# Two experts searched first in the token layout, the other six behind expert 0's layers

**Profiler page.** The page is one execution under the profiler, slowest core; times in us unless marked ns, Lnnn a source line. Parts: engine busy times, 40 slices in busy tenths (PEclk is TensorE's granted clock), DMA queues, the critical chain, the costliest instruction groups (busy, mean ns, idle before and its releaser), DMA issues. The chain is left out here.

```text
span 968.7 us, 16373 instructions
## 1 busy us (share of the span) xinstructions
PE 833.4 (86%) x6051; PEld 451.2 (47%) x6051; DVE 647.4 (67%) x1449; ACT 469.9 (49%) x633; POOL 316.7 (33%) x511
## 2 busy tenths in 40 slices
PE   6788899899999989999988999872039999999996
PEld 4443344345444444544434534341026667766664
DVE  7877868858688777597875777445876545444441
ACT  2565666764766765567766567632502211122210
POOL 3651433331424512434422212220034334433222
PEclk9899999999999999999999999995559999999998
DMA  4000000000100020200002100204912444341211
GB/s 153 23 1 23 1 23 1 2 2 17 50 23 1 2 89 1 67 1 2 1 8 83 45 1 2 89 23 137 345 35 57 109 126 124 61 106 22 22 22 23
DMA packets 34851, 46.51 MB, mean 48 GB/s; under 512 B 2184, under 2 KB 30928, under 8 KB 34640
## 3 DMA queue, kind: packets, MB, share of 16 engines
q1 hardware_dynamic: 28624, 36.89, 11.5%
q0 software_dynamic: 6144, 8.52, 5.4%
HBM read 32.69 MB, written 12.72 MB: 47 GB/s over the span
## 5 line engine op out<-in xcount | busy, mean ns | idle before, releaser
L960 ACT ACTIVATE p_buf<-ps 128x1024 f32<-128x1024 f32 x288 | 279.5, 1024 | 151.4 <-PE ps L416 134.6
L788 POOL TENSOR_SCALAR_AFFINE_SELECT p_buf<-p_buf 128x512 f32<-128x512 f32 x128 | 97.0, 782 | 303.6 <-ACT p_buf L960 215.2
L446 PE MATMUL ps<-p_buf,vv 128*17 128x512 f32 (+3 forms) x1664 | 154.0, 471 | 3.9 <-DVE p_buf L1320 3.9
L416 PE MATMUL ps<-qx,kd 32*128 32x512 f32 (+3 forms) x1280 | 135.4, 516 | 15.6 <-ACT p_buf L960 12.4
L2185 ACT ACTIVATE h_t<-ps,b_t 128x512 f32<-128x512 f32 x64 | 44.0, 687 | 202.6 <-PE ps L2106 202.6
L2106 PE MATMUL ps<-tok_t,w_sb 128*128 128x512 f32 x256 | 114.0, 604 | 0.0
L2116 PE MATMUL ps<-w_sb,h_t 128*128 128x256 f32 x512 | 112.5, 381 | 0.8 <-ACT h_t L2185 0.8
L2116 PEld LDWEIGHTS ps<-w_sb,h_t 128*128 128x128 f32 x512 | 96.8, 190 | 15.1 <-ACT h_t L2185 1.6
L1320 DVE SCALAR_TENSOR_TENSOR p_buf<-ps,p_buf 128x1024 f32<-128x1024 f32 x64 | 78.2, 1222 | 36.3 <-ACT p_buf L960 18.5
L416 PEld LDWEIGHTS ps<-qx,kd 32*128 32x128 f32 x1280 | 57.2, 190 | 83.4 <-issue 80.2
L359 PE MATMUL ps<-w_t,h_t 128*128 128x512 f32 (+1 forms) x224 | 78.5, 495 | 6.5 <-ACT p_buf L960 3.2
(11 more groups left out here) (320 smaller groups left out, 1239.4 us busy)
## 6 DMA issues: line engine op xcount, KB each, us to landing
w_sb<-in_L_ffn_w_dram SPq DMA_DIRECT2D x16, 1024.0 KB, 9.0
h_table<-xr SPq DMA_DIRECT2D x3, 1056.0 KB, 4.7
x_in<-in_L_attn_x_dram SPq DMA_DIRECT2D x6, 512.0 KB, 4.0
out_dram<-xr SPq DMA_DIRECT2D x3, 1024.0 KB, 5.2
xr<-in_L_attn_x_dram SPq DMA_DIRECT2D x3, 1024.0 KB, 5.6
h_table<-xr SPq DMA_DIRECT2D x2, 528.0 KB, 3.2
xr<-in_L_attn_x_dram SPq DMA_DIRECT2D x2, 512.0 KB, 5.1
p_buf<-in_L_wmod_dram SPq DMA_DIRECT2D x1, 1024.0 KB, 8.4
```

The costliest lines, as they stand in the source:

```text
L416: m = pe.matmul(o, key, qx[r, par, t0:t0 + w], start=True, stop=not run)
L446: m = pe.matmul(ps[32 * h:32 * h + HD + 1, 6, o:o + w], vv[:, (gi // NG) % 2, i, HG * (gi % NG) + h, :], p_of(gi, u)[:, h, lo:lo + w], sta ...
L788: m = pool.affine_select(p, p, [[0, HG], [1, P]], ALU.is_ge, 0.0, base=0, channel_multiplier=-1)
L960: act.activation(p_of(gi, u)[:, 2 * a:2 * a + 2, :], buf(w), ACT.Exp, scale=0.25).then_inc(free_of(w)[0], 1)
```

**Old kernel.**

- time, median of 3 runs: 970.11 us (969.04 to 972.59)
- span of the profiled execution: 968.7 us
- PE busy: 833.4 us (86%)
- DVE busy: 647.4 us (67%)
- ACT busy: 469.9 us (49%)
- POOL busy: 316.7 us (33%)
- PE busy in 690 to 705 us: 1.92 of 15.00 us, granted clock 0.50
- PE busy in 745 to 755 us: 10.00 of 10.00 us, granted clock 1.00

**Reference program.**

```python
# x: (4, 1024, 256); E = 8 experts, K = 512 tokens for each
mod = (silu(c) @ wmod).reshape(4, 6, 1, -1)
sa, ca, ga, sb, cb, gb = mod[:, 0], ..., mod[:, 5]
h = layernorm(x) * (1 + ca) + sa
x = x + ga * attention(h)          # 16 heads of 16, top-k of features and keys
h = layernorm(x) * (1 + cb) + sb
scores = softmax(h @ router_w + router_b)       # (4096, 8)
G, idx = top_k(scores.T, 512)                   # each expert picks 512 tokens
toks = h[idx]
h1 = relu(einsum('ekh,ehf->ekf', toks, w1) + b1)    # 256 -> 1024
eo = einsum('ekf,efh->ekh', h1, w2) + b2            # 1024 -> 256
y = zeros.at[idx].add(eo * G)
return x + gb * y
```

**Modification.** Experts 0 and 1 (the pair) are searched on `probs` as it stands: compares of seven candidates against 32 tiles, a sum, and a matmul with ones for each of the two in each round. Their picks are ranked with a matmul and a scan, and their tokens are gathered. The search over all experts (in the transposed layout) follows: its first two rounds are counted by ACT alone (seven counts), rounds 2 to 5 stand behind pieces of expert 0's layer 1, rounds 6 to 9 behind the tiles of its layer 2; the choice and ranks of the others stand in expert 1's layer 1. The gate rows are gathered from DRAM by POOL instead of built by DVE. The three regions are one; the general path has explicit meetings of its own.

```diff
-        with nc.Block() as blk:          (twice: general path, experts; now in the first region)
+                def pair_round(r):
+                    last = r % HALF == HALF - 1
+                    keys = upper2 if r < HALF else key2
+                    for e in range(PAIR):
+                        dve.tensor_tensor(ind2[:, e], keys[:, e, :].unsqueeze(1).to_broadcast([P, 7, NTALL]),
+                                          cand2[:, e, 0:7].unsqueeze(2).to_broadcast([P, 7, NTALL]), ALU.is_ge)
+                        dve.drain()
+                        with nc.allow_low_precision("counts of up to 32"):
+                            dve.tensor_reduce(cnt2[:, e, :], ind2[:, e], AX.X, ALU.add)
+                        dve.drain().then_inc(s_cnt2, 1)
+                    if not last:
+                        for e in range(PAIR):
+                            dve.tensor_scalar(nxt2[:, e, :], steps[:, :], step_of(r + 1), cand2[:, e, 7:8], ALU.mult, ALU.add)
+                    for e in range(PAIR):
+                        dve.wait_ge(s_tot2, PAIR * r + e + 1)
+                        dve.scalar_tensor_tensor(reach2[:, e, :], tot2[e], 1.0, need[:, 2, :], ALU.mult, ALU.is_ge,
+                                                 accum_out=reached2[:, e:e + 1])
+                        dve.drain()
...
+                def count_all(r):
+                    pe.wait_ge(s_cnt_a, r + 1)
+                    if r >= ALONE:
+                        pe.wait_ge(s_cnt, r - ALONE + 1)
+                    pe.matmul(tot(r), same_b[:, :], cnt[:, :], start=True, stop=True).then_inc(s_tot, 1)
...
# PE, order of the work
+                pe.wait_ge(f_pr, LAST + 2)
...
+                for e in range(PAIR):
+                    before_pair(e)
                 ids_of(0)
+                count_all(0)
                 ids_of(1)
                 pe.wait_ge(s_b1, 1)
-                turn_first()
-                ids_of(2)
-                layer1(0)
-                ids_of(3)
+                turn_first(0)
+                turn_first(1)
+                count_all(1)
+                turn_first(2)
+                turn_first(3)
+                for f in range(FO):
+                    layer1(0, f)
+                    if f % 2:
+                        count_all(2 + f // 2)
+                for q in range(CC):
+                    if q == 2:
+                        turn(1)
+                    layer2(0, q)
+                    count_all(6 + q)
+                for f in range(FO):
+                    layer1(1, f)
+                    if f == 0:
+                        pe.wait_ge(s_held, 1)
+                        pe.matmul(off4, before_e[:, :], held[:, :], start=True, stop=False)
+                        pe.wait_ge(s_held, 2)
+                        pe.matmul(off4, same_e[:, :], begun[:, :], start=False, stop=True).then_inc(s_off, 1)
+                    if f == 3:
+                        pe.wait_ge(s_sel, 1)
+                        for a in range(2):
+                            m = pe.transpose(ps[:, 0, a * P:(a + 1) * P], rank[:, a, :], ident[:, :])
+                        m.then_inc(s_slT, 1)
+                    if f == 6:
+                        ids_of(2)
# ACT
+                for r in range(3):
+                    counts_above(r)
+                for f in range(FO):
+                    first_layer(0, f)
+                    if f % 2:
+                        counts_above(3 + f // 2)
+                for r in range(7, RND):
+                    counts_above(r)
# DVE, order of the work behind the pair's ten rounds
+                pick(0)
+                pick(1)
+                place_pair(0)
+                split_slots(0, 1, place2[:, 0, :].unsqueeze(2))
+                one_hots(0)
+                upper_bits()
+                take_ids(0)
+                place_pair(1)
+                split_slots(1, 2, place2[:, 1, :].unsqueeze(2))
+                one_hots(1)
                 dve.memset(begun[:, 0:1], 0.0)
+                search_round(0)
+                take_ids(1)
+                search_round(1)
+                take_first()
+                for r in range(2, HALF):
                     search_round(r)
                 keys_of_lower()
+                search_round(HALF)
+                dve.wait_ge(s_b, 16)
+                for q in range(CC):
+                    contribute(0, q)
+                    if q == 2:
+                        take_turned(1)
+                    search_round(6 + q)
+                select_others()
+                rank_others()
# POOL
+                def gates_of(e):
+                    for k in range(CC):
+                        pool.indirect_dma_start(gbk[:, e % 2, k, :], None, gb_table,
+                                                bass.IndirectOffsetOnAxis(bat_u[:, e, k:k + 1], 0)).then_inc(s_gb[e % 2], 16)
...
+                for e in range(PAIR):
                     gather(e)
+                    gates_of(e)
                 for e in range(E):
+                    if e == 1:
+                        gather(3)
                     scatter(e)
+                    if e == 0:
+                        gather(2)
+                    if e + PAIR < E:
+                        gates_of(e + PAIR)
+                    if e in (1, 2):
+                        gather(2 * e + 2)
+                        gather(2 * e + 3)
```

More of the change, by code:

```diff
@@ L29 @@
 RND = 10
+ALONE = 2
 HALF_BITS = 15
@@ L63, in build_kernel @@
         by_step = sb("by_step", [P, RND, 8])
-        sides = sb("sides", [P, 8])
-        need = sb("need", [P, 7])
+        sides = sb("sides", [P, 2, 8])
+        need = sb("need", [P, 3, 7])
+        steps = sb("steps", [P, 8])
+        zeros = sb("zeros", [P, P])
+        same_b = sb("same_b", [P, P], BF16)
+        ones_b = sb("ones_b", [P, P], BF16)
+        not_before = sb("not_before", [P, P], BF16)
         bad_f = sb("bad_f", [1, 1], I32)
@@ L1621, in build_kernel, with sg @@
-        s_pr, s_out, s_var2, s_rstd2 = (sem(n) for n in ("s_pr", "s_out", "s_var2", "s_rstd2"))
-        with nc.Block() as blk:
+            fst.close()
+            gen = ExitStack()
+            def sg(name, shape, dt=F32):
+                return gen.enter_context(nc.sbuf_tensor("gen_" + name, shape, dt))
+            x_in = sg("x_in", [P, NT, D])
+            x_res = sg("x_res", [P, NT, D])
+            st = sg("st", [P, NT, 6])
+            mv = sg("mv", [P, NT, 2])
+            var_e = sg("var_e", [P, NT])
@@ new lines, in build_kernel @@
+            q_st = sg("q_st", [P, NT, HG, 2, HD])
+            k_st = sg("k_st", [P, NT, HG, 2, HD])
+            v_st = sg("v_st", [P, NT, HG, HD + 1])
+            q_rows = sg("q_rows", [P, T])
+            k_rows = sg("k_rows", [P, T])
+            q_tile = sg("q_tile", [P, P])
+            sc = sg("sc", [P, T])
+            work = sg("work", [P, T])
+            top8 = sg("top8", [P, TOPK])
+            neg_m = sg("neg_m", [P, 1])
+            prob = sg("prob", [P, T])
+            prob_t = sg("prob_t", [P, NT, P])
@@ L1718, in _ @@
                         m.then_inc(s_woT, 1)
-                        pe.matmul(ps[:, 7, :], pick_b[:, :], mod_rows[:, 0:2 * D], start=True, stop=True).then_inc(s_bc, 1)
+                        pe.matmul(ps[:, 7, :], pick_b[:, :], mod_rows[:, 0:2 * D], start=True, stop=True).then_inc(s_woT, 1)
                         def turn(t):
@@ L1969, in build_kernel @@
[L1969 to L1982, removed]
@@ new lines, in build_kernel @@
+            key = sb("key", [P, 2 * P])
+            reach = sb("reach", [P, 7])
+            reached = sb("reached", [P, 1])
+            cand = sb("cand", [P, 8])
+            nxt = sb("nxt", [P, 8])
+            cnt = sb("cnt", [P, 7], BF16)
+            bits2 = sb("bits2", [P, 2, PAIR, NTALL], U32)
+            upper2 = sb("upper2", [P, PAIR, NTALL])
+            lower2 = sb("lower2", [P, PAIR, NTALL])
+            key2 = sb("key2", [P, PAIR, NTALL])
+            ind2 = sb("ind2", [P, PAIR, 7, NTALL], BF16)
@@ new lines, in build_kernel @@
+            cnt2 = sb("cnt2", [P, PAIR, 7], BF16)
+            reach2 = sb("reach2", [P, PAIR, 7])
+            reached2 = sb("reached2", [P, PAIR])
+            cand2 = sb("cand2", [P, PAIR, 8])
+            nxt2 = sb("nxt2", [P, PAIR, 8])
+            picked = sb("picked", [P, PAIR, 2 * NTALL], BF16)
+            run2 = sb("run2", [P, PAIR, 2 * NTALL])
+            rank2 = sb("rank2", [P, PAIR, 2 * NTALL])
+            place2 = sb("place2", [P, PAIR, NTALL])
+            held = sb("held", [P, 4])
@@ new lines, in build_kernel @@
+            s_cnt2, s_tot2, s_picked, s_before = sem("s_cnt2"), sem("s_tot2"), sem("s_picked"), sem("s_before")
+            s_held, s_off, s_sel, s_slT, s_oh, s_ids, s_idx = (sem(n) for n in (
+                "s_held", "s_off", "s_sel", "s_slT", "s_oh", "s_ids", "s_idx"))
+            s_b1in, s_b, s_b1T, s_b1 = sem("s_b1in"), sem("s_b"), sem("s_b1T"), sem("s_b1")
+            s_w12 = [sem(f"s_w12_{i}") for i in range(WB)]
```

(153 more changed lines are left out.)

459 lines of the change are left out of this document (217 added, 242 removed).

**Forecast.** The prediction took VectorE and its hand-overs, then TensorE's gapless layer matmuls, as the bound: 1.5 us gained early, 12.4 + 1.2 + 1.0 + 0.3 + 0.9 added, +14.3, taken as 13, giving 983 us, range 975 to 990.

**Outcome.** Change in run time: +3.9%.

The changed kernel takes 1009.01 us (median of five executions, 1000.49 to 1012.98) where the kernel before takes 970.11 (968.85 to 973.07): ratio 1.0394, 95% interval 1.0364 to 1.0424. It is 39 us slower. The profiled execution is the fastest of the five, 1000.49 us, so its trace shows about 30 of the 39; a second trace of the same kernel, further down, shows the rest.

The account below looks back on a forecast made before the run.

Parts of the forecast that it names:

- The step from the last probabilities to the first count shrinks from 6.9 to 2.3 us: Ahead of the layers, VectorE's region ends, transpose and key split go; searching probabilities in place saves 4.6 us.
- Ten rounds cost 3.2 us each, 5 more in all than before: Pair search: two compares, two sums (about 0.39 us each) and small steps per round; 32 us in all against 27.2.
- The way to the other side: Pair rounds cost 2.2 us, region change nothing; layers start 13 us earlier, stalls 2.5 each; 968 us; chance of faster 0.08.
- The way from the threshold to layer 1 gets 2 us shorter, and layer 1 starts 1.5 us earlier: Last candidate to layer 1, 23.5 us before: ranking one expert saves about 4, two ScalarE-only rounds give about 2 back.
- Each of four tiles in expert 0's layer 2 costs 3.1 us, one of them 1.2 more: 13.6: TensorE waits for contribution, four counts and hand-overs: 12.4 us for four tiles, plus 1.2 for copying expert 1's turned tokens.
- Waits for the held counts, a late turn and one set of index matmuls: 2.2 us: Added behind layer 1's start: held counts 1.0 us, late turn of expert 2 0.3, extra index matmuls among the layers 0.9.
- the sum: All forecast terms over the kernel: -1.5 + 12.4 + 1.2 + 1.0 + 0.3 + 0.9 = +14.3 us, taken as 13.
- The gates' gather takes VectorE work that TensorE hid anyway, and the end is unchanged.: In the experts' layers and at the end: gathering gates removes only hidden VectorE work; no term in the sum.

Follow-up runs that it names:

- the second four: The changed kernel run once more, unaltered, for a second trace: 1011.08 us (1009.76 to 1012.54), ratio 1.0404 to the kernel before.

**Why the prediction was wrong.**

The prediction said slower, 983 us with a range of 975 to 990; 1009 was measured. The direction and the mechanism behind it were right, and a second cause of about the same size was missed.

**The main cause of the measured 39 us is two costs that add up.** First, GpSimd's list became too long: it now also gathers the gate rows from DRAM, and the tokens of experts 2 to 7 later. With the gates of experts 2 to 7 built by VectorE again and nothing else changed, the kernel took 991.2 us instead of 1009 to 1011 (18 to 20 us less). Second, TensorE waits in expert 0's layer 2 for search counts that VectorE makes only after it has taken the tile. With those two steps of VectorE swapped, the kernel took 998.7 us (10 to 12 less). With both, it took 978.1, a ratio of 1.0078 to the kernel before: 31 to 33 of the 39 us are these two.

Point by point:

- *The step from the last probabilities to the first count shrinks from 6.9 to 2.3 us.* It shrank to 4.0. With one program region VectorE still stands for 3.3 us where the branch around the general path is; I had booked nearly all of the 5.0 us of idle time at the region ends as saved.
- *Ten rounds cost 3.2 us each, 5 more in all than before.* They took 30.8 us against 27.2, 3.6 more. A compare and a sum of 224 elements took 0.39 us each, as estimated. The way to the other side, 968 us, was added up without the 2.2 us of waits and index matmuls of the forecast; with them it comes to 970.
- *The way from the threshold to layer 1 gets 2 us shorter, and layer 1 starts 1.5 us earlier.* 21.4 us instead of 23.5, and 1.2 earlier. Right, but the second by luck in part: 1.7 us too much saved ahead of the rounds and 1.4 too much charged for them nearly cancel.
- *Each of four tiles in expert 0's layer 2 costs 3.1 us, one of them 1.2 more: 13.6.* The waits are 2.94, 2.84, 4.21 and 2.84 us, 12.8. Right. What I left out is what the waits do to the clock: the granted clock falls to 0.88 as the mean of 755 to 765 us (0.50 in 764 to 766), and the last tile takes 5.39 us for matmuls that take 3.7 at full clock. With the search round put ahead of the tile's contribution the waits shrank to 1.6 us, and all four tiles ran at full clock. The Trainium skill, "TensorE: Matmul & The Clock Gate", section "HAM oscillation — how this bites in real kernels", states that TensorE, waiting between groups of matmuls, can be put back to the low one of its two levels, 1.2 instead of 2.4 GHz; the trace agrees, with half again the time for the same tile.
- *Waits for the held counts, a late turn and one set of index matmuls: 2.2 us.* TensorE lost 4.9 to 5.4 us over experts 1 to 4, where six sets of index matmuls of 0.95 us now stand instead of three; two of these three simply moved there from expert 0's stretch. That stretch took about 2 us longer to feed than I had it: its layer-1 matmuls took 17.3 us where the kernel before has 16.3 (the first eight 6.66 against 3.68 for the next eight, with the granted clock at 0.58 in 720 to 730 us), and layer 2 waited 0.77 for ScalarE's last piece, which index matmuls and transposes had covered before. In all TensorE's last layer 2 came 19.8 us late in the faster trace where the sum gave 14.3. These 5.5 us are about a fifth of the 26 by which the forecast missed.
- *"The gates' gather takes VectorE work that TensorE hid anyway, and the end is unchanged."* This is the step that failed. I priced the VectorE work that goes and not the GpSimd work that comes. GpSimd's busy share of 33% looked free, but an indirect scatter there takes 4.6 us from one tile to the next, of which only 1.6 count as busy. In the kernel before, its list already took 29.3 to 30.7 us from one expert's last scatter to the next up to expert 3, against TensorE's 29.7 for an expert: it was full there. In the changed kernel four scatters and four gate gathers take GpSimd 24.1 us, and with two experts' token gathers between them 39.1 to 39.4, where TensorE needs 32.6 for the first of these experts and 28.5 to 30.6 for the others. Its last scatter of an expert, 27.6 to 28.7 us behind the start of that expert's layer 2 before, stands 29.6, 39.4, 46.1 and 54.7 us behind it for experts 0 to 3. The first 9.8 of this come where GpSimd has stood 14.9 us for expert 2's token numbers, which come from the late search. It catches up 4.4 to 4.8 with each later expert, too little: the kernel ends 32.5 us behind the start of the last layer 2 instead of 22.7. Put into the kernel before alone, the gathered gates moved this from 22.7 to 32.2 and the time to 983.2 us (ratio 1.0109). That is 11 us more than its 972.1, and the changed kernel gained 18 to 20 when they were taken out of it: in the kernel before, TensorE did not come to wait for GpSimd. That one gathers four experts' tokens ahead of the first scatter, the changed one two; that this makes the difference was not run by itself.
- *Not seen at all: GpSimd's lateness reaches TensorE.* The gate rows of expert 5 stand in GpSimd's list behind the scatter of expert 3, and VectorE needs that scatter's landing as well (a scatter took 3.9 us from issue to landing; by this estimate it alone would have cost 3.7 of the 9.06 us below). In four of the first five executions and all of the second four the time was 1007.6 us or more; a trace of such an execution has TensorE idle for 9.06 us in expert 5's layer 2, while VectorE waits 14.38 us for these rows, and 2.5 us more behind it, with the granted clock at 0.50. The execution of 1000.5 us has no such wait. Without the weight loads of experts 4 to 7, so that these computed with the weights of experts 0 to 3, the trace has no such wait and all four executions took 998.3 to 1001.3 us. With the loads, three of GpSimd's gaps were 7.6, 7.3 and 5.6 us, without them 4.4, 3.3 and 2.7.

The Trainium skill, "Perfetto Trace Analysis", section "DMA Instruction — SWDGE (GPSIMD)", says that such an instruction's row ends when the descriptors are written, not when the data has landed. The trace agrees: the last gate row's gather ends in its row at 924.1, and VectorE is released at 926.7.

What stays open: the remaining 6 us with both costs undone are seen on TensorE (2.3 in expert 0's layer 2, 5.8 over experts 1 to 4, -2.5 ahead of them, where the first eight layer-1 matmuls took 5.1 us and not 6.7 for a reason that no run shows) and fit the small matmuls and waits that the late search puts among the layers, but no run took these away one by one. Why a 2 MB load makes GpSimd's next transfer start later, and only in some executions, was not tried.

**What to carry to other kernels.**

An engine that only issues transfers needs its own sum, from one issue to the next in its list and not from its busy share, before work is given to it; here GpSimd was 33% busy over the whole kernel, and in the experts' layers its list took 29.3 to 30.7 us for an expert against TensorE's 29.7. When a list runs in order, a small job placed behind a large one (a gate row behind a scatter, a count behind a contribution) makes its consumer wait for the large one: put first what another engine waits for, where the buffers allow it (no run tried this for the gate rows). Where an engine has work for each of several steps, compare its longest step, not its mean, with the step of the engine it feeds.

**What the runs showed of the hardware.**

- An indirect scatter of 128 rows on GpSimd, with a small operation and a drain ahead of it, repeats every 4.5 to 4.8 us (1.56 busy); four gathers issued without a drain between them repeat every 1.25 us. Behind a drain the next transfer starts 2.5 to 3.5 us after the small operation when another transfer has just been issued, and 0.8 to 1.0 us after it when GpSimd had been idle (1.5 in one of seven cases of one trace), leaving out the longer gaps of the next point.
- A gap before an indirect transfer can grow from 2.8 to 5.6 to 7.7 us when another engine has issued 2 MB of plain loads in the 4 us before it; in one trace of the changed kernel it did so behind three loads of three, in another behind one (6.66, then 3.74 and 2.76). Without these loads the longest was 4.4.
- Waits of 3 to 4 us between matmul groups of 3.7 us let TensorE's granted clock fall once, in the last of four groups in one trace (0.88 in 755 to 765 us, 0.50 in 764 to 766) and in the second and the fourth in another (5.39 us each); a wait of 9.06 us cost 2.5 us more in the matmuls behind it.
- Joining three program regions into one shortened VectorE's idle time between the last probabilities and its next work from 4.98 to 3.27 us, no further.
